# A buffer set of its own for the first slot of a mixture-of-experts stage

### What is the reference?

```python
logits = xf @ Wr + br                      # xf: 2048 tokens x 256, 8 experts
probs = softmax(logits, axis=-1)
topw, topi = top_k(probs, 2)
topw = softmax(topw, axis=-1)
comb = zeros((T, 8)).at[arange(T)[:, None], topi].add(topw)
h = gelu(einsum('td,edf->etf', xf, W1) + b1[:, None, :])   # 256 -> 1024
eo = einsum('etf,efd->etd', h, W2) + b2[:, None, :]        # 1024 -> 256
out = x + einsum('etd,te->td', eo, comb)
```

### Which lines change?

The rows of slot 0 get a row tile of their own (`xg_first`), a bank of their own for the turning (`ps_first`), a turned copy of their own (`xgT_first`, the second half of `oT`) and a semaphore of their own. SyncE issues the loads of slots 0 and 1 one behind the other; TensorE turns both ahead of `hidden(0)`, and ScalarE copies both ahead of the first gelu. TensorE no longer turns slot 1 between `hidden(0)` and `hidden(1)`. The counts that `xg_loaded` is compared with fall by one load. VectorE's `take(1)` moves ahead of `copy_first_matrix(1)`, and SyncE's load of slot 2, which waits for slot 1 to be turned and taken, stands directly behind the first two loads. `ring[2]`, now waited for as well, was last used by the result of the second fore tile; that of the third is in `ring[3]`.

```diff
+        xg_first = xn[:, BLOCKS[-2][1] * JT, :]
         xgT = oT[:, 0, :, :]
+        xgT_first = oT[:, 1, :, :]
...
-        ps_x, ps_y = ring[0], ring[1]
+        ps_x, ps_y, ps_first = ring[0], ring[1], ring[2]
...
-            def load_slot(s):
+            def load_slot(s, to=xg, loaded=xg_loaded):
                 row = sp.value_load(slot_row[0:1, bass.ds(s, 1)], min_val=0, max_val=ROWS - P)
-                sp.dma_start(xg, routed[bass.ds(row, P), :]).then_inc(xg_loaded, 16)
+                sp.dma_start(to, routed[bass.ds(row, P), :]).then_inc(loaded, 16)
...
-            load_slot(0)
-            load_next_slot(1)
+            load_slot(0, xg_first, xg_first_loaded)
+            load_slot(1)
...
-            xgT_out(1)
+            xgT_out(1, ps_first, xgT_first)
+            xgT_out(2)
             gelu(0, first=True)
 
             act.wait_ge(ring_done, max(RING["fore_result", i] for i in range(FORE)) + 1)
             for e in range(FORE_ROOM, X):
                 load_expert(act, e)
-            xgT_out(2)
...
-            for k in range(2):
+            for k in range(3):
                 pe.wait_ge(ring_read[k], sum(RING_READS[x[0]] for x in RING if RING[x] % BANKS == k))
...
             pe.wait_ge(tables, 2)
+            rows_transposed(16, xg_first, xg_first_loaded, ps_first)
             rows_transposed(16)
-            hidden(0)
-            rows_transposed(32)
+            hidden(0, xgT_first)
 
             def steady(s):
                 hidden(s + 1)
-                rows_transposed(16 * s + 48)
+                rows_transposed(16 * s + 32)
                 result(s)
...
-            take(0, 16)
+            take(0, 16, xg_first, xg_first_loaded)
+            take(1, 16)
             copy_first_matrix(1)
-            take(1, 32)
 
             def steady(s):
-                take(s + 2, 16 * s + 48)
+                take(s + 2, 16 * s + 32)
                 copy_first_matrix(s + 2)
                 weigh(s)
```

More of the change, by code:

```diff
@@ L481, in build @@
         tables = sem("tables")
+        xg_first_loaded = sem("xg_first_loaded")
         xg_loaded = sem("xg_loaded")
@@ L875, in _, with xgT_out @@
             act.activation(warm[:, 1:2], warm[:, 0:1], ACT.Gelu)
-            def xgT_out(n_done):
+            def xgT_out(n_done, frm=ps_x, to=xgT):
                 act.wait_ge(xt_done, n_done)
-                act.activation(xgT, ps_x[:, 0:D].rearrange("p (c t) -> p c t", c=C), ACT.Copy).then_inc(xt_out, 1)
+                act.activation(to, frm[:, 0:D].rearrange("p (c t) -> p c t", c=C), ACT.Copy).then_inc(xt_out, 1)
             def gelu(s, first=False):
@@ L1109, in _, with rows_transposed, hidden @@
                       "fore_result": fore_result})
-            for k in range(2):
+            for k in range(3):
                 pe.wait_ge(ring_read[k], sum(RING_READS[x[0]] for x in RING if RING[x] % BANKS == k))
             pe.wait_ge(sub_done, 2 * (LAST + 1))
-            def rows_transposed(n_loaded):
-                pe.wait_ge(xg_loaded, n_loaded)
+            def rows_transposed(n_loaded, rows=xg, loaded=xg_loaded, to=ps_x):
+                pe.wait_ge(loaded, n_loaded)
                 for c in range(C):
-                    mm = pe.transpose(ps_x[:, c * P:(c + 1) * P], xg[:, c * P:(c + 1) * P], ident[:, :])
+                    mm = pe.transpose(to[:, c * P:(c + 1) * P], rows[:, c * P:(c + 1) * P], ident[:, :])
                 mm.then_inc(xt_done, 1)
-            def hidden(s):
+            def hidden(s, turned=xgT):
                 pe.wait_ge(xt_out, s + 1)
@@ L1132, in hidden @@
                     for c in range(C):
-                        mm = pe.matmul(hidden_chunk(k), w1s[:, c, k * P:(k + 1) * P], xgT[:, c, :],
+                        mm = pe.matmul(hidden_chunk(k), w1s[:, c, k * P:(k + 1) * P], turned[:, c, :],
                                        start=(c == 0), stop=(c == C - 1))
@@ L1470, in column, with take @@
                 return a[:, bass.ds(s, 1), k:k + 1].rearrange("p s w -> p (s w)")
-            def take(s, n_loaded):
-                dve.wait_ge(xg_loaded, n_loaded)
+            def take(s, n_loaded, rows=xg, loaded=xg_loaded):
+                dve.wait_ge(loaded, n_loaded)
                 dve.tensor_copy(slot_cols[:, bass.ds(s, 1), :].rearrange("p s w -> p (s w)"),
-                                xg[:, D:RW]).then_inc(wi_out, 1)
+                                rows[:, D:RW]).then_inc(wi_out, 1)
             TABS = done[0]
```

### Where does the old version spend its time?

The page is one execution under the profiler, slowest core; times in us unless marked ns, Lnnn a source line. Parts: engine busy times, 40 slices in busy tenths (PEclk is TensorE's granted clock), DMA queues, the critical chain, the costliest instruction groups (busy, mean ns, idle before and its releaser), DMA issues.

```text
span 576.1 us, 17619 instructions
## 1 busy us (share of the span) xinstructions
PE 526.3 (91%) x5654; PEld 450.0 (78%) x5655; DVE 333.6 (58%) x996; ACT 287.8 (50%) x704; POOL 167.1 (29%) x305
## 2 busy tenths in 40 slices
PE   6899999999999999735969999999999999999990
PEld 4577668777778778534959999999999999999980
DVE  5476687788687888876122544444444444444430
ACT  3478778678775776611422444444444444444440
POOL 3020423342154227457221222222222222222221
PEclk9799999999999999765998999999999999999996
DMA  6999994000001012879298222222222222222211
GB/s 191 333 333 333 334 344 155 3 2 2 2 2 39 2 43 79 265 270 320 72 358 274 35 35 36 37 36 36 37 37 37 37 37 37 37 37 37 37 19 18
DMA packets 51666, 63.04 MB, mean 109 GB/s; under 512 B 3095, under 2 KB 47648, under 8 KB 51491
## 3 DMA queue, kind: packets, MB, share of 16 engines
q1 hardware_dynamic: 38232, 44.02, 24.3%
q0 software_dynamic: 7152, 9.38, 9.8%
q10 hardware_dynamic: 6234, 8.98, 4.5%
HBM read 32.79 MB, written 29.58 MB: 108 GB/s over the span
## 4 chain that ended last, share of the span: by engine, by line
PE 87%; DVE 5%; issue 3%; DMA 1%; ACT 1%; ACTq 1%; POOL 1%; DVEq 0%; POOLq 0%
PE ps_s L1133 23%; PE ring L1143 21%; PE ring L997 5%; PE ring L1026 5%; PE ring L966 5%; PE ring L951 4%; PE ring L1011 4%; PE ps_s L988 2%; PE ring L1044 2%; PE ring L1055 2%; PE ring L1034 2%; PE ring L1093 2%; PE ring L1102 2%; PE ring L944 1%; PE ring L1119 1%
## 5 line engine op out<-in xcount | busy, mean ns | idle before, releaser
L1133 PEld LDWEIGHTS ps_s<-oT,x 128*128 128x128 f32 x1152 | 136.1, 194 | 5.0 <-issue 2.5
L1133 PE MATMUL ps_s<-oT,x 128*128 128x128 f32 x1152 | 136.6, 278 | 2.6 <-ACT oT L879 2.6
L1143 PE MATMUL ring<-experts,probsT 128*128 x576 | 130.4, 379 | 0.8 <-DVE gates L1495 0.8
L736 POOL DMA_INDIRECT out_x<-onorm,slot_tok x36 | 60.5, 1679 | 206.6 <-DVE onorm L1497 206.6
L1143 PEld LDWEIGHTS ring<-experts,probsT 128*128 128x128 f32 x576 | 106.7, 190 | 14.2 <-issue 1.2
L890 ACT ACTIVATE probsT<-ps_s,cols 128x128 f32<-128x128 f32 x288 | 92.8, 367 | 39.2 <-PE ring L1143 29.9
L1454 DVE COPY x<-experts 128x512 f32 x144 | 62.6, 476 | 38.7 <-PE ps_s L1133 37.6
L879 ACT ACTIVATE oT<-ring 128x256 f32<-128x256 f32 x36 | 13.8, 384 | 123.4 <-PE ring L1119 118.9
L680 POOL TENSOR_SCALAR veps<-mv 128x1 f32<-128x1 f32 (+1 forms) x52 | 11.7, 225 | 137.0 <-DVE mv L1210 134.9
L799 ACT ACTIVATE probs<-experts 128x512 f32<-128x512 f32 x64 | 38.9, 632 | 11.4 <-DVE experts L1243 11.1
L1239 DVE TENSOR_REDUCE smax<-ps_s 128x16 f32<-128x1024 f32 x32 | 38.4, 1201 | 10.2 <-PE ps_s L988 10.1
(11 more groups left out here) (186 smaller groups left out, 701.0 us busy)
## 6 DMA issues: line engine op xcount, KB each, us to landing
routed_rows<-empty SPq DMA_DIRECT2D x1, 17550.0 KB, 66.3
experts<-in_w SPq DMA_DIRECT2D x12, 1024.0 KB, 10.6
experts<-in_w ACTq DMA_DIRECT2D x8, 1024.0 KB, 10.2
xn<-routed_rows SPq DMA_DIRECT2D x39, 130.0 KB, 2.1
x<-in_x SPq DMA_DIRECT2D x4, 512.0 KB, 8.5
out_x<-x SPq DMA_DIRECT2D x4, 512.0 KB, 3.7
experts<-in_mats SPq DMA_DIRECT2D x3, 512.0 KB, 4.8
b_rows<-in_vecs SPq DMA_DIRECT2D x1, 1024.0 KB, 10.1
```

Source lines behind the costliest of these rows:

```text
L736: pool.indirect_dma_start(out=out, out_offset=bass.IndirectOffsetOnAxis(ap=slot_tok[:, 0:1], axis=0), in_=ysb[:, :], in_offset=None, compu ...
L1133: mm = pe.matmul(hidden_chunk(k), w1s[:, c, k * P:(k + 1) * P], xgT[:, c, :], start=(c == 0), stop=(c == C - 1))
L1143: pe.matmul(ps_y[:, 0:D], hidT[:, k, :], experts[:, bass.ds(e * EW + (C * FF + k * D), D)], start=(k == 0), stop=(k == KF - 1)).then_inc(y ...
```

### How long did it take before?

| what | value |
|---|---|
| median of 3 runs (lowest to highest) | 577.61 us (576.86 to 577.87) |
| profiled execution: its own time | 577.89 us |
| profiled execution: span | 576.1 us |
| TensorE matmul busy | 526.3 us, 91% of the span |
| TensorE weight load busy | 450.0 us, 78% |
| VectorE / ScalarE / GpSimd busy | 58% / 50% / 29% |
| chain that ended last, TensorE's share | 87% |
| granted TensorE clock, mean | 0.953 |

### Did it help?

Run time went down by 1.2%.

The changed kernel takes 570.16 us (median of 4 runs, 568.93 to 571.00), the kernel before 577.74 us (median of 4, 576.86 to 579.81). The ratio is 0.9879, with a 95% interval of 0.9851 to 0.9906: 7.6 us saved, between about 5.4 and 8.6.

What follows compares the result with a forecast made beforehand. The prediction took TensorE to bound the kernel where the change acts, idle once between hidden(0) and hidden(1). Starting result(0) 7.8 us earlier, less 0.3 us for small new waits, gave 577.6 - 7.5 = 570.1 us, range 569.1 to 572.3.

Steps and rivals of the forecast that it cites:

- The sum: Whole kernel: result(0) starts 7.8 us earlier, less 0.3 us for small new waits, so 577.6 - 7.5 = 570.1 us.
- the rest of the loop: Everything after result(0): it should move forward as a whole, with slot 3's rows landing before hidden(2) ends.
- Slot 1's rows and the copy: Between hidden(0) and hidden(1): TensorE waits for rows until 300.09, then ScalarE's copy at 302.25; the change removes both waits.
- The clock: At hidden(1): idle time lowers the granted clock to 0.65, so it takes 5.77 us against 3.85 of hidden(0).
- my slower outcome: Slot 2's rows queue behind matrix transfers; result(0) starts about 309.1, runs 1.9 us longer; 579.8 us; slower by over 0.2%: 0.02.
- Slot 2's rows: Before result(0): slot 1 taken at about 294.3, rows land at about 300.3 by the same 6.0 us, before needed.
- The small new waits: Not placed anywhere in the kernel: 0.3 us taken off the 7.8 us gain.

### Why was the prediction right?

The main cause of the measured outcome: before the change TensorE had nothing to do for 5.9 us between the products of slots 0 and 1 (296.96 to 302.86 us, but for one turning), ran the next product at a lowered clock (5.77 us for what takes 3.85), and even at full clock would have waited soon for slot 2's rows (1.00 us in a run of the kernel before whose idle time was filled). All of it came from the one row buffer, which put the loads of slots 1 and 2 behind each other and behind the turning, at 5.2 and 5.3 us, and from ScalarE's copy behind its own transfers. The change takes them out together: the second product of slot 0 starts 8.17 us after its first one starts, instead of 15.74, and 7.28 us of this are left when the last slot but one starts its second product. The kernel takes 570.16 us instead of 577.74.

Point by point:

- The sum. I forecast 7.8 us earlier for the second product of slot 0, and 7.5 us in the end, so 570.1 us, with a range of 569.1 to 572.3. Measured were 7.57 us, 7.28 us and 570.16 us. I said that the rest of the loop would move forward as a whole; from the second product of slot 0 to that of slot 34 it took 246.43 us, against 246.14 before. That the whole time agrees to 0.1 us is luck, as four executions of the changed kernel alone spread from 568.93 to 571.00 us; what the profiles bear out is the terms of the sum, within 0.3 us.
- Slot 1's rows and the copy. I said that TensorE waits first for the rows (there at 300.09) and then for ScalarE's copy (302.25), and that both waits go. They went: the 64 matmuls of the first two slots are one piece. That each was a hold of its own was shown: with the copy alone put back behind the transfers the whole gain was lost (577.83 us; from slot 0's first product to slot 34's second 262.4 us, against 254.6 with the full change and 261.9 before), and with the copy alone moved forward in the kernel before nothing was gained (577.25 us, against 578.09 measured beside it; 263.1 us).
- The clock. I said that the idle time costs clock, 5.77 us against 3.85 at a granted clock of 0.65. With small products that nobody reads put into the idle time of the kernel before, the clock stayed at 1.00 and the product took 3.83 us. The Trainium skill, "TensorE: Matmul & The Clock Gate", section "HAM oscillation — how this bites in real kernels", describes this: a wait for a transfer lets the engine be throttled, and the next tile starts cold; the trace agrees: in the changed kernel with VectorE's take of slot 1 put back behind its copy of the matrix, the 16 matmuls behind a wait of 3.7 us for a load took 5.97 us, at a granted clock of 0.50, where such a product takes 3.46 otherwise. That is 2.5 us, where my slower outcome had put 1.9 on the same product, a price read from the other one.
- Slot 2's rows. I said that they would land at about 300.3 us, just before they are needed, by the same 6.0 us from the take. They were taken at 299.82 us and wanted at 300.11. This is the tightest point of the changed kernel, and the take's place holds it: with that one instruction put back behind the copy of the matrix, the kernel took 575.54 us, and 6.4 of the 7.3 us were lost in its profile. The slower outcome that I named, these rows queueing behind the matrix transfers, did not come up; the load took 5.2 us beside them, and 5.7 when it was asked for later.
- The load's price in that stretch. A load of 130 KB lands in 2.1 us in the median over the whole kernel before, and in 5.1 to 6.6 us here, over all the runs. The Trainium skill, "DMA: Bandwidth & Descriptors", section "Rules for kernel authors", says that transfers issued by different engines run on the same 16 DMA engines and interleave; the trace agrees: SyncE's load shares them with the transfers that ScalarE issues, at a DMA share of 1.08.
- The small new waits. I took off 0.3 us without naming them. They are a gap of 0.55 us ahead of the second product of slot 0, 0.26 us within it (3.72 against 3.46), and 0.06 us in the product after it (3.63 against 3.57). Against this the first two products together took 7.41 us, 0.3 less than twice 3.85. Together that is 0.6 us where I had 0.3, and it is why 7.28 us were left and not 7.5.

What the reading before the change left out is that slot 2's rows were already a third hold there, hidden under the low clock. It didn't touch the sum, since the change removes this hold as well, but a smaller change argued from the same rows would have been forecast wrongly. With the idle time filled, 2 us of clock were won and 0.2 us came out in the profiled execution (whole time 576.22 us, not clearly faster than before). With ScalarE's copy moved forward, the idle time filled and the one row buffer kept, TensorE waited 2.9 us for slot 2's rows, and the kernel took 578.13 us against 577.93 for the kernel before beside it: nothing gained.

### What carries over to other kernels?

Where a pipeline starts, list every hold that the first iterations meet (rows, copy, clock, next rows) with the time at which each would end by itself; removing one gives only the distance to the next, and a change pays when it removes all that end close together. With one buffer, count the loads in series, not the one whose wait the profile shows. A second buffer for the first iteration alone is cheap, but look also for the small instruction that sets the buffer free: here its place in VectorE's order carried most of the gain. And when you move an instruction alone to test it, look at what stands behind it on its engine: the copy moved forward held the transfers behind it back by over 3 us.

### What did the runs show of the hardware?

- Nearly the same idle time didn't have the same price. Behind 5.9 us (with one turning in it) 32 matmuls took 5.77 us, behind 5.6 us without anything 6.69, against 3.85 at full clock. In the first case the granted clock fell between 300 and 301 us (0.57 in that us), over 2 us ahead of the product that began at 302.86, and was back at 1.00 at 307. In the second it fell only between 302 and 303 us (0.52), with the product due at 302.85, and was back at 309. So part of the first stretch of low clock was spent on a wait, and nearly all of the second on work.
- A row load's wait that ends only just in time still costs. Behind the turning of slot 2 there was no gap before the change, when the rows had been there for 1.75 us. There were 0.55 us in the changed kernel, where they came 0.3 us ahead, and 0.64 to 0.74 us where TensorE had waited for them. In the program `result` begins with the load of a register, which stands behind that wait; that this is the reason was only argued.
- In every run ScalarE was held 1.8 to 2.9 us by one issue of a 1 MB transfer, the third or fourth of the last four, against 0.4 to 0.6 us for the first two. The DMA engines were as full at those first two (in the kernel before the DMA share was 1.12 from 297 to 298 us), so a full DMA alone does not explain it; the cause stays open.
